# MLP steps of a graph network: an earlier W3 product, and four buffers for the second norm's rows

**Profiler page.** The page is one execution under the profiler, slowest core; times in us unless marked ns, Lnnn a source line. Parts: engine busy times, 40 slices in busy tenths (PEclk is TensorE's granted clock), DMA queues, the critical chain, the costliest instruction groups (busy, mean ns, idle before and its releaser), DMA issues.

```text
span 6086.2 us, 84731 instructions
## 1 busy us (share of the span) xinstructions
PE 3896.8 (64%) x19812; PEld 3163.1 (52%) x19814; DVE 2951.8 (48%) x6773; ACT 1055.9 (17%) x3224; POOL 4466.4 (73%) x4182
## 2 busy tenths in 40 slices
PE   3344334656566555555557999999876666666664
PEld 3333334556556543333346777777654444444443
DVE  6555556555555555555565555555551111111114
ACT  2222223100000010000002111111452222222222
POOL 7777776677777767777774777777258888888884
PEclk6666666666665665555558999999975555555556
DMA  5111112111111221111124555555245555555554
GB/s 160 53 53 53 53 52 61 52 52 52 52 52 52 58 59 53 53 53 53 53 63 129 156 157 160 159 157 157 58 72 70 73 71 70 70 71 72 70 70 103
DMA packets 553910, 484.96 MB, mean 80 GB/s; under 512 B 101177, under 2 KB 480441, under 8 KB 553858
## 3 DMA queue, kind: packets, MB, share of 16 engines
q0 software_dynamic: 226304, 272.90, 22.4%
q1 hardware_dynamic: 321170, 208.24, 11.6%
q10 hardware_dynamic: 6384, 3.21, 0.2%
HBM read 399.56 MB, written 84.39 MB: 80 GB/s over the span
## 4 chain that ended last, share of the span: by engine, by line
DMA 31%; POOL 29%; issue 17%; PE 15%; DVE 4%; ACT 3%; ACTq 1%; DVEq 0%; POOLq 0%; another core or an unknown queue 0%; SPq 0%
POOL space L563 25%; DMA sums<-R,RX 16%; DMA space<-table,IX 8%; PE ps L1482 8%; POOL sums L602 4%; DMA space<-in_x,IX 4%; DMA space<-table_p,IX 3%; ACT space L650 2%; PE ps L1619 1%; PE ps L1628 1%; DVE acc L1029 1%; PE ps L1609 1%; PE ps L1514 1%; PE ps L1660 1%; PE ps L1672 1%
## 5 line engine op out<-in xcount | busy, mean ns | idle before, releaser
L563 POOL DMA_INDIRECT space<-table,IX x1664 | 1583.5, 952 | 577.5 <-issue 514.7
L1482 PE MATMUL ps<-space 128*128 128x128 f32 x4992 | 1139.9, 421 | 1098.0 <-ACT space L650 556.9
L1482 PEld LDWEIGHTS ps<-space 128*128 128x128 f32 x4992 | 1066.2, 324 | 1166.5 <-issue 871.5
L602 POOL DMA_INDIRECT sums<-R,RX x832 | 1294.1, 1555 | 399.6 <-issue 211.6
L1029 DVE TENSOR_TENSOR acc<-acc,ps 128x128 f32 x2496 | 717.0, 287 | 896.7 <-PE ps L1482 638.1
L563 POOL DMA_INDIRECT space<-table_p,IX x832 | 787.3, 946 | 306.8 <-issue 258.1
L563 POOL DMA_INDIRECT space<-in_x,IX x832 | 789.1, 948 | 258.5 <-issue 253.0
L1746 PE MATMUL ps<-Mw,ET 128*128 128x128 f32 x1664 | 420.2, 432 | 477.4 <-ACT Mw L855 470.7
L1378 DVE TENSOR_TENSOR ET<-ps,srcF 128x512 f32<-128x512 f32 x196 | 135.6, 692 | 1112.9 <-PE ps L1746 1107.1
L1746 PEld LDWEIGHTS ps<-Mw,ET 128*128 128x128 f32 x1664 | 361.5, 320 | 535.2 <-ACT Mw L855 397.4
L628 ACT COPY IX<-srcI 128x8 int32 (+1 forms) x418 | 81.3, 195 | 2716.8 <-DMA space<-table,IX 1976.8
(11 more groups left out here) (215 smaller groups left out, 5164.8 us busy)
## 6 DMA issues: line engine op xcount, KB each, us to landing
space<-in_edge_attr_t SPq DMA_DIRECT2D x104, 512.0 KB
space<-table_q SPq DMA_DIRECT2D x832, 64.0 KB
space<-table_x SPq DMA_DIRECT2D x832, 64.0 KB, 2.0
space<-table,IX POOLq DMA_INDIRECT x1664, 2.5
space<-in_x,IX POOLq DMA_INDIRECT x832, 2.5
space<-table_p,IX POOLq DMA_INDIRECT x832
sums<-R,RX POOLq DMA_INDIRECT x832, 3.3
sums<-zeros SPq DMA_DIRECT2D x30, 320.0 KB
```

The lines of the kernel that those rows point to most:

```text
L563: pool.indirect_dma_start(G[b][:, j, :], None, table, bass.IndirectOffsetOnAxis(ap=IX[b][:, j:j + 1].bitcast(u32), axis=0),).then_inc(gath ...
L602: pool.indirect_dma_start(sums_d[table], bass.IndirectOffsetOnAxis(ap=RX[q % 2][:, j:j + 1].bitcast(u32), axis=0), R[q % 2][:, j, :], None ...
L1482: last = mm(bank(2 * b, 2)[:, j * P:(j + 1) * P], rows[:, j, :], O[b][:, j, :], start=True, stop=True)
```

**Timings so far.**

| | us |
|---|---|
| median of 3 runs | 6098.09 |
| lowest, highest | 6089.16, 6102.29 |
| profiled execution | 6088.35 |
| its span | 6086.2 |
| busy PE, DVE, ACT, POOL | 3896.8, 2951.8, 1055.9, 4466.4 |

**Reference program.**

```python
msg_sum = segment_sum(h_message, tgt_idx)        # h_message = h @ W3 + b3
h_V = _layernorm(h_V + msg_sum / cnt, g1, beta1)             # norm 0
dh = relu(h_V @ Wd1 + bd1) @ Wd2 + bd2
h_V = _layernorm(h_V + dh, g2, beta2)                        # norm 1
x = _layernorm(x + h_V)                                      # norm 2
# fourth layer
h1 = segment_sum(edge_val * x[edge_dst], edge_src)
```

**Change tried.** On TensorE the W3 product of a unit moves: step n made that of unit n+1 at its start, and now makes that of unit n+2 between the turn of unit n (with the positions of the batch before it) and the source rows and the first FFN product. The product of unit 2 stands before the second FFN product of unit 0. The rows Y of the second norm take four buffers in turn, not two; VectorE's wait before it writes one is for the third norm of the unit four back, not two back.

```diff
@@ -168,7 +168,7 @@
         A_in = [in_space(n * UNIT * P, UNIT, P) for n in range(2)]
         XT_in = [space[:, (2 + n) * UNIT * P:(3 + n) * UNIT * P] for n in range(2)]
         HD = [space[:, (4 + h) * UNIT * P:(5 + h) * UNIT * P] for h in range(4)]
-        Y = [in_space((8 + n) * UNIT * P, UNIT, P) for n in range(2)]
+        Y = [in_space((8 + n) * UNIT * P, UNIT, P) for n in range(4)]
         T_end, TX, A_end, B_end = (acc[:, (1 + n) * SPAN:(2 + n) * SPAN].rearrange("p (a b) -> p a b", b=P)
                                    for n in range(4))
         XT_end, HT_end = (acc[:, (5 + n) * SPAN:(6 + n) * SPAN] for n in range(2))
@@ -831,7 +831,7 @@
                         act.wait_ge(row_index, 1)
                     evacuate_r(*mixed_batch(n - LAG - 1), 5)
                 if blocks_in(n - 2):
-                    normalised(Y[n % 2], Y[n % 2], n, 1, n - 2).then_inc(z_ready, 1)
+                    normalised(Y[(n - 2) % 4], Y[(n - 2) % 4], n, 1, n - 2).then_inc(z_ready, 1)
                 if blocks_in(n):
                     act.wait_ge(turned[3], n + 1)
                     if n >= 2:
@@ -839,7 +839,7 @@
                     w = P * blocks_in(n)
                     nc.scalar.copy(XT_in[n % 2][:, 0:w], bank(1)[:, 0:w]).then_inc(acc_set[3], 1)
                 if blocks_in(n - 3):
-                    normalised(unit_of(X, n - 3), Y[(n - 3) % 2], n, 2, n - 3).then_inc(t_ready[3], 1)
+                    normalised(unit_of(X, n - 3), Y[(n - 3) % 4], n, 2, n - 3).then_inc(t_ready[3], 1)
                 if blocks_in(n):
                     hidden(n)
                 if 0 <= n - LAG < MIXED:
@@ -1299,15 +1299,15 @@
 
                 n = blocks_in(u)
                 dve.wait_ge(ffn_product, u + 1)
-                if u >= 2:
-                    dve.wait_ge(t_ready[3], u - 1)
-                nc.vector.tensor_tensor(Y[u % 2][:, 0:n, :], blocks_of(bank(6), P, n), over(vec[:, VBD2, :], n), ALU.add
+                if u >= 4:
+                    dve.wait_ge(t_ready[3], u - 3)
+                nc.vector.tensor_tensor(Y[u % 4][:, 0:n, :], blocks_of(bank(6), P, n), over(vec[:, VBD2, :], n), ALU.add
                                         ).then_inc(ffn_read, 1)
                 dve.wait_ge(ffn_read, u + 1)
 
             def scale_and_residual(u):
 
-                y = Y[u % 2][:, 0:blocks_in(u), :]
+                y = Y[u % 4][:, 0:blocks_in(u), :]
                 dve.wait_ge(z_ready, u + 1)
                 step(nc.vector.tensor_tensor(y, y, over(vec[:, VG2, :], blocks_in(u)), ALU.mult))
                 step(nc.vector.tensor_tensor(y, y, unit_of(X, u), ALU.add))
@@ -1323,10 +1323,10 @@
                     spread_alone(n - LAG - 1)
                 if blocks_in(n - 2):
                     ffn_and_bias(n - 2)
-                    last = unit_statistics(n, 1, Y[n % 2], n - 2)
+                    last = unit_statistics(n, 1, Y[(n - 2) % 4], n - 2)
                 if blocks_in(n - 3):
                     scale_and_residual(n - 3)
-                    last = unit_statistics(n, 2, Y[(n - 3) % 2], n - 3)
+                    last = unit_statistics(n, 2, Y[(n - 3) % 4], n - 3)
                 if norm_sets(n):
                     step(last)
                     for k, u, c in norm_sets(n):
@@ -1713,6 +1713,7 @@
             turn_input(0)
             window_sums(ITERATIONS - 1, 1, 1, STEPS - 1, 1)
             hidden_product(0)
+            mean_product(2)
             ffn(0)
 
 
@@ -1760,13 +1761,13 @@
 
             def mlp_step(n):
 
-                if blocks_in(n + 1):
-                    mean_product(n + 1)
                 t = n - LAG
                 if 0 <= t < MIXED:
                     dst_alone(t)
                 if blocks_in(n):
                     turn_input(n)
+                if blocks_in(n + 2):
+                    mean_product(n + 2)
                 if 0 <= t < MIXED:
                     src_alone(t)
                 if blocks_in(n):
```

**Estimate beforehand.** The prediction took the MLP steps on TensorE and ScalarE, feeding GpSimd's scatters too slowly, as the bound. Terms of 8.8, 3.6 and 1.5 us made about 14 us less: 6084 us, between 6074 and 6096 in 8 of 10 cases.

**Effect.** Run time stayed within half a per cent, down by 0.26%.

The changed kernel takes 6077.39 us (median of 12 runs, 6069.82 to 6083.19) where the kernel before took 6092.09 us in 12 runs of the same session (6087.52 to 6102.29). The ratio is 0.9974, 95% interval 0.9966 to 0.9981. By this ratio it is 15.8 us less, between 11.6 and 20.7; the two medians differ by 14.7.

What follows compares the result with a forecast made beforehand.

Steps and rivals of the forecast that it cites:

- the scatters on GpSimd wait for the MLP steps: From about 4398 us: GpSimd sat 131.5 us for ScalarE's rows; a shorter MLP step moves the end by as much.
- the first FFN product would then wait for ScalarE's copy: MLP steps with unit and batch: first FFN product starts about 1.1 us earlier in each of 8, 8.8 us.
- the product's 0.9 us leaves each of the first four steps: Four steps before those with a batch: W3 product leaves the path between one unit's FFN and the next turn, 3.6 us.
- most of it hidden: VectorE's 16.7 us wait for the third norm: four Y buffers remove it, mostly hidden behind the same chain, counted 1.5 us.
- the clock might fall two or three steps earlier: TensorE in the MLP steps: each such step costs about 9 us, giving about 6110 us; chance of slower 0.06.

**Why the prediction was right, and which term was too small.**

The forecast was 6084 us, a gain of 14 us taken from the 6098.09 us of the first three runs. The measured gain is 15.8 us (11.6 to 20.7), and the trace shows 16.9 us in the stage of the MLP steps, from the last sum over edges of the third layer to the first batch of the loop of scatters behind the steps (218.6 us before, 201.7 after). The time came out at 6077.39 us; of the 6.6 us between it and the forecast 6.0 lie in the starting point, since the twelve runs of the kernel before have a median of 6092.09 us.

The main cause is the W3 product made one step earlier. VectorE opened each MLP step with a wait for it (36.4 us in 11 waits), so its one-hot came late and TensorE stood still before the first FFN product. Moved alone, with two Y buffers, it made the stage 9.9 us shorter, some 1.4 of them because TensorE's clock fell for a moment in one of steps 5 to 11 of that trace and in two before. It is the earlier step that counts and not the place: made a step earlier but left at the start of the step, the steps with a batch still took 13.4 us; put in the new place but not made earlier, steps 6 to 10 took 15.2 to 16.9 where they had taken 14.34, with a fall of the clock in all but the shortest, and the kernel became slower than before (6101.98 us for 6094.61).

Point by point:

- That the scatters on GpSimd wait for the MLP steps, so that what these save moves the end: right. From the first batch of the loop to the last scatter it took 1455.4 us before and 1456.0 after.
- That the first FFN product would then wait for ScalarE's copy and start 1.1 us earlier in each of the 8 steps that hold a unit and a batch, 8.8 us in all: right in kind, too high in size. Steps 6 to 10 went from 14.34 us to between 13.36 and 13.40, some 0.95 each; step 8 had taken 15.79 before, 1.45 us more by a fall of TensorE's clock. Step 5 gained 3.4 us, of which 1.45 is such a fall too; with the product moved alone it took 12.36 us, and the buffers took it to 11.50. Steps 11 and 12 gained nothing (26.98 us in all after, 25.48 before, the difference one such fall), since only a one-block product is made there, or none. The eight steps gave 8.1 us with both parts and 7.5 with the product alone, and in both one fall less is counted in. That this comes near to 8.8 is partly luck.
- That the product's 0.9 us leaves each of the first four steps, 3.6 us in all: right for steps 1 to 3. Steps 1 and 2 went from 11.46 to 10.57 us, and back to 11.46 with the product at the start of the step. Step 4 gained nothing from the product alone (12.73 us for 12.72), so the four steps gave 2.8 us.
- That the wait for the third norm was "most of it hidden", so that four Y buffers are worth 1.5 us: this term was too small. The buffers alone gave 4.3 us, and 7.0 us on top of the moved product (16.9 - 9.9). Most of it came behind the last unit, where the forecast did not look: there TensorE has little to do but the merge of a batch, the merge waits for VectorE's one-hot, and that stood behind VectorE's 2.9 us wait for the third norm. The merges of batches 7 and 8 came 7.85 us apart for 10.05, and this part of the stage became 4.4 us shorter. The other part is steps 4 and 5: with the product moved alone, step 4 stayed at 12.73 us, because VectorE's wait for the third norm grew from 16.7 to 36.9 us in all; with both it takes 10.72.
- That the clock might fall two or three steps earlier, at about 9 us a step, and turn the gain into a loss: it did not. The second FFN product slowed from 0.49 to 0.63 or 0.64 us in the same step 12 in both kernels. No run shows the price of 9 us; the single falls in steps 5 to 11 cost 1.4 to 1.6 us each.

The step that fell short is thus the way the buffers were priced: their wait was set against the steps that have a product to wait for, and not looked up in the steps behind them, where nothing else hides it. That the sum came so near is in part luck, for the errors went opposite ways: the product was priced at 12.4 us (8.8 and 3.6) and gave 9.9 alone, the buffers at 1.5 us and gave 7.0 on top of it.

The whole-run interval of the buffers alone includes no change (0.9984 to 1.0002); that they gain 4.3 us by themselves is read from one trace. So is the 7.0 us on top of the moved product: by their whole runs the product alone (0.9971 to 0.9989) and both parts together (0.9966 to 0.9981) can't be told apart.

**What to carry to other kernels.**

A product that another engine reads first thing in its next step belongs one step ahead, and what decides is when the reader gets it, not where the maker has room for it: in the roomier place, but no earlier step, it cost time. When one wait of an engine is removed, look at the next wait in that engine's order, for it can take over: here the wait for the third norm more than doubled until the rows it guards got more buffers. And price a wait in every stretch in which it occurs, the last steps of a pipeline too, where the chain that hid it has ended.

**What the runs showed of the hardware that was not expected.**

TensorE's clock fell from its full level (2.4 GHz) to the lower one (1.2 GHz) for some 3 us in single steps, in the midst of the MLP steps. The first row below is from step 7 of the kernel before, which had no fall; the others lie around the first FFN products of step 8, which had one (stretch in us, its length, PE busy, count, granted clock, DMA share, GB/s):

```profile
4414.80:4419.50 4.70, 4.64 (x14) 1.00 0.65 100
4429.20:4430.40 1.20, 1.20 (x3) 1.00 0.60 55
4430.40:4434.40 4.00, 4.00 (x7) 0.57 0.58 100
4434.40:4441.00 6.60, 6.60 (x57) 1.00 0.23 51
```

Step 8 took 15.79 us where its neighbours took 14.34, so one fall costs 1.45 us. The DMA traffic does not tell the two steps apart: its share was 0.65 at full clock in step 7 and 0.58 in the fall.

The falls went with TensorE's wait for the one-hot ahead of the first FFN products. In steps 5 to 10 that wait is 1.88 us in the kernel before and with the buffers alone, and 2 of 6 steps had a fall in each. It is 2.78 us with the product in its new place but not early, and 5 of 6 had one. In the three kernels with the early product it is at most 0.26 us, and 1 of 18 had one. So the longer wait went with more falls, and of the 8.1 us that steps 5 to 12 gained, some 1.4 is one fall less. That the wait brings the fall about, so that a short wait costs more than itself, is not shown: these are single traces, most steps with the 1.88 us wait had no fall, and the one fall of the changed kernel, in step 11, came behind a wait of 1.34 us for ScalarE's copy. The Trainium skill, "TensorE: Matmul & The Clock Gate", section "A second HAM failure mode: psum-queue depth-cycling", describes a clock that goes back and forth because TensorE idles briefly and often between groups of products; it does so for a bf16 kernel, and these falls behind short waits agree with it in kind.
